# Attention in a fused kernel: the row maxima of a head computed in units of 512, 384 and 256 + 128 keys instead of 512, 384 + 128 and 256

**Trace summary.** The page is one execution under the profiler, slowest core; times in us unless marked ns, Lnnn a source line. Parts: engine busy times, 40 slices in busy tenths (PEclk is TensorE's granted clock), DMA queues, the critical chain, the costliest instruction groups (busy, mean ns, idle before and its releaser), DMA issues.

```text
span 1186.0 us, 18691 instructions
## 1 busy us (share of the span) xinstructions
PE 877.8 (74%) x5472; PEld 517.4 (44%) x5473; DVE 683.2 (58%) x2537; ACT 498.5 (42%) x1104; POOL 428.7 (36%) x497
## 2 busy tenths in 40 slices
PE   4678875687588880498732897988889888945987
PEld 4555554446355550376610222333333333323766
DVE  4733433775643347555551777777777787164543
ACT  4322221505122211765400146656556566657652
POOL 1055553300265542410134455474563622233100
PEclk9989998795699995699855559989889899767998
DMA  5711112002011112000003430321311300000002
GB/s 148 223 37 36 38 35 67 24 0 71 19 41 37 36 28 71 0 1 0 1 0 53 54 51 14 48 42 15 56 27 30 55 3 3 1 1 0 1 1 72
DMA packets 53405, 42.69 MB, mean 36 GB/s; under 512 B 9862, under 2 KB 48723, under 8 KB 53329
## 3 DMA queue, kind: packets, MB, share of 16 engines
q1 hardware_dynamic: 46784, 31.74, 13.3%
q0 software_dynamic: 4992, 9.32, 3.0%
q10 hardware_dynamic: 1552, 0.70, 0.2%
HBM read 18.27 MB, written 11.40 MB: 25 GB/s over the span
## 4 chain that ended last, share of the span: by engine, by line
PE 51%; DVE 18%; issue 11%; ACT 6%; DMA 4%; POOL 3%; another core or an unknown queue 3%; DVEq 2%; SPq 1%; ACTq 1%; POOLq 0%
PE psum L1383 7%; PE psum L1345 4%; PE psum L768 4%; PE psum L1367 4%; PE psum L754 4%; PE psum L1313 3%; PE psum L1169 3%; PE psum L717 2%; DMA arena<-xhat_rows,gather_row 2%; PE psum L1132 2%; PE psum L1141 2%; DVE cst L1453 2%; ACT arena L1548 2%; DVE half_stats L439 2%
## 5 line engine op out<-in xcount | busy, mean ns | idle before, releaser
L1453 DVE CUSTOM_DVE_ANT_0 cst<-psum,rot 128x512 bf16<-128x512 f32 (+3 forms) x512 | 227.9, 487 | 92.8 <-PE psum L1345 87.0
L1548 ACT ACTIVATE arena<-psum 128x1024 f32<-128x1024 f32 (+1 forms) x192 | 167.6, 884 | 119.1 <-PE psum L1367 116.8
L1345 PE MATMUL psum<-arena 48*128 48x512 bf16 (+3 forms) x512 | 139.0, 344 | 73.6 <-DVE row_max L1453 37.1
L650 DVE TENSOR_SCALAR arena<-psum,gate_b1T 128x128 f32<-128x128 f32 x312 | 88.0, 344 | 150.4 <-PE psum L759 69.2
L1367 PE MATMUL psum<-arena 51*128 51x512 bf16 (+3 forms) x512 | 131.9, 330 | 3.6 <-ACT arena L1548 2.5
L806 POOL DMA_INDIRECT arena<-xhat_rows,gather_row x78 | 75.9, 972 | 155.9 <-DVE scatter_row L638 131.4
L1634 POOL TENSOR_SCALAR_AFFINE_SELECT arena<-arena 128x384 f32<-128x384 f32 x128 | 63.7, 521 | 164.5 <-ACT arena L1548 164.5
L1345 PEld LDWEIGHTS psum<-arena 48*128 48x128 bf16 x512 | 42.9, 99 | 165.6 <-DVE row_max L1453 116.4
L812 POOL DMA_INDIRECT result_rows<-arena,scatter_row x78 | 77.9, 998 | 98.4 <-DVE arena L658 82.3
L1383 PE MATMUL psum<-arena 128*32 128x512 f32 (+3 forms) x1024 | 107.7, 523 | 2.4 <-POOL arena L1637 2.4
L754 PE MATMUL psum<-arena 128*128 x156 | 90.5, 663 | 21.4 <-ACT arena L690 12.9
(11 more groups left out here) (252 smaller groups left out, 1736.3 us busy)
## 6 DMA issues: line engine op xcount, KB each, us to landing
arena<-cut SPq DMA_DIRECT2D x192, 64.0 KB
xhat_rows<-xh SPq DMA_DIRECT2D x16, 256.0 KB, 2.3
arena<-result_rows SPq DMA_DIRECT2D x8, 512.0 KB, 6.1
x<-in_L_attn_x SPq DMA_DIRECT2D x4, 512.0 KB, 7.7
arena<-in_L_ffn_w SPq DMA_DIRECT2D x1, 2048.0 KB, 9.3
out<-x SPq DMA_DIRECT2D x4, 512.0 KB, 3.2
arena<-xhat_rows,gather_row POOLq DMA_INDIRECT x78, 2.5
result_rows<-arena,scatter_row POOLq DMA_INDIRECT x78
```

Of the source, the lines that this page charges most:

```text
L650: last = nc.vector.tensor_scalar(hidT[:, k % 2, c, :], bank[4 + k % 2][:, c * P:c * P + P], b1T[:, bass.ds(e * FC + c, 1)], 0.0, ALU.add, ...
L1345: mm = pe.matmul(to[:, col:col + (k + 1) * P], q_stack[b % STACKS][rows, h, k * P:k * P + P], k_stack[b % STACKS][rows, h, 0:(k + 1) * P], ...
L1453: last = nc.vector.tensor_tensor_reduce(masked_scores[:, number % 2, col:col + n_keys], frm[:, col:col + n_keys], mask[:, S - n_keys:], 1. ...
L1548: nc.scalar.activation(to, frm, ACT.Exp, scale=DH ** -0.5).then_inc(s["prob"], 1)
```

**Timings so far.**

| | before |
|---|---|
| median of 3 runs | 1188.74 us (1185.46 to 1192.91) |
| profiled execution | 1187.77 us |
| its span in the trace | 1186.0 us, mean granted TensorE clock 0.842 |
| TensorE matmul busy | 877.8 us (74%) |
| VectorE busy | 683.2 us (58%) |
| ScalarE busy | 498.5 us (42%) |
| GpSimd busy | 428.7 us (36%) |
| chain that ended last | PE 51%, DVE 18%, issue 11%, ACT 6% |
| masked maxima, line 1453, all forms | 512 instructions, 227.9 us busy, 92.8 us of idle time before them |
| matmuls of the maxima, line 1345 | 512 instructions, 139.0 us busy, 73.6 us of idle time before them |
| matmuls of the exponents, line 1367 | 512 instructions, 131.9 us busy, 3.6 us of idle time before them |

**Reference program.**

```python
q, k, v = (to_heads(q), to_heads(k), to_heads(v))       # 16 heads, dh = 8
q = _apply_rope(q, cos, sin)
k = _apply_rope(k, cos, sin)
scores = jnp.einsum('bhqd,bhkd->bhqk', q, k) * scale
causal = jnp.tril(jnp.ones((S, S), dtype=bool))          # S = 512
scores = jnp.where(causal, scores, jnp.finfo(scores.dtype).min)
attn = jax.nn.softmax(scores, axis=-1)
out = jnp.einsum('bhqk,bhkd->bhqd', attn, v)
```

**Patch.** The block of 128 keys (k = 0) moves from the second unit to the third, behind the block of 256 keys (k = 1). In TensorE's program the second unit then ends with the 384-column matmul, the 256-column matmul takes the place of the 128-column one ahead of `side(i, hh, 1)`, and the 128-column matmul takes the place behind it and ends the third unit. VectorE reads 512, then 384, then 256 and 128. The 128-column block goes to columns 384 to 511 of its bank as before.

```diff
-            MAX_UNITS = ((3,), (2, 0), (1,))
+            MAX_UNITS = ((3,), (2,), (1, 0))
@@ tensor, the loop over heads
                         side(i, hh, 0)
                         if mx:
-                            maxima(i, hh, 1, 2, False)
+                            maxima(i, hh, 1, 2, True)
                         if ex and hh % 2:
                             exponents(i - 1, hh - 1, 2, False)
                         if ex:
                             exponents(i - 1, hh, 3, True)
                         if mx:
-                            maxima(i, hh, 1, 0, True)
+                            maxima(i, hh, 2, 1, False)
                         side(i, hh, 1)
                         if mx:
-                            maxima(i, hh, 2, 1, True)
+                            maxima(i, hh, 2, 0, True)
                         if ex and hh % 2:
                             exponents(i - 1, hh, 2, True)
                         side(i, hh, 2)
```

**After the run.** Slower: a run takes 9.7% more time than it did.

| | before | after |
|---|---|---|
| median (10 runs each) | 1191.6 us (1185.46 to 1198.55) | 1316.48 us (1300.83 to 1334.13) |
| ratio to before, 95% interval | | 1.0968 [1.0919, 1.1017] |
| profiled execution, its span | 1187.77 us, 1186.0 us | 1314.93 us, 1313.1 us |
| mean granted TensorE clock of the span | 0.842 | 0.759 |
| TensorE matmul busy | 877.8 us | 986.3 us |

The kernel became 9.7% slower. VectorE works about as long as before; TensorE's same 5472 matmuls are busy for 108.5 us more.

What follows compares the result with a forecast made beforehand. In the attention TensorE was the longer of the TensorE-VectorE pair, waiting only 32.2 us for maxima. New waits of 7 x 12 x 0.42 us = 35 us, less about 5 us, gave net +30 us: 1219 us, range 1196 to 1244.

Steps and rivals of the forecast that it cites:

- what moves: 256-column matmul, now ahead of the sums, waits for the 512-key read: 1.2 us lost in the head shown.
- the other end of the loop: VectorE's 1.4 us of reads after the sums, against about 1.0 us of TensorE matmuls: 0.4 us a head.
- the waits: TensorE's waits for maxima: 35 us new, about 5 us back at the next head's 512-column matmul, net +30 us.
- the step from waits to time: Net +30 us of TensorE waits taken as added kernel time: 1219 us, range 1196 to 1244 us.
- the other side: VectorE's 28.6 us idle before the 256-key block falls, TensorE's slack absorbs the wait: about 1174 us; faster by over 1%: 0.06.

**Why the prediction was wrong in size and right in direction and place.**

**The main cause.** The change makes TensorE wait for VectorE's read of the 512 keys ahead of the sums and jobs, where it waited behind them before. TensorE works in program order, so work that was ready stands behind the wait. With these waits TensorE's clock, granted at a mean of 0.83 of full speed over the attention before, is granted at 0.63. The same 2420 matmuls of the stage were busy for 450.7 us in place of 343.1. That is 107.7 of the 125 us that the stage grew; TensorE's idle time grew by 17.4 us. Three runs show the wait to be what sets it off. With the 256-column matmul put back behind the sums, the rest of the change kept, the kernel took 1208.2 us in place of 1316.5. With TensorE's program as changed, but VectorE's read of the 512 keys cut to 128 of them, 0.4 us less in each head, it took 1203.5 us. With the kernel before and nothing but such a wait added, it took 1253.5 us in place of 1192.2, with the clock of the stage at 0.75. That is about half of the loss; the rest came with the new units, about 48 us of it with the third unit split around the sums.

**Right: what moves.** The prediction said that nothing is added or removed, and that the loss comes from the 256-column matmul, which would stand ahead of the sums and wait there. Its waits went from 22.3 to 54.9 us. For one head it forecast a wait of 1.2 us; the head in the same place of a body showed 1.21 us.

**Right in kind, not in size: the other end of the loop.** It said that the third unit (256 and 128 keys), complete only behind the sums, tightens the loop, and priced this at 0.4 us a head, against an estimate of 1.0 us of matmuls for which it shows no row. With both matmuls of that unit ahead of the sums the kernel took 1268.6 us, so its late end is worth about 48 us of the loss, but only together with the wait: with both behind the sums the unit is as late, and the kernel only 1.2% slower than before.

**Near: the waits.** It forecast 35 us of new waits and 5 us given back, 30 us net. TensorE's waits for maxima went from 37.1 to 65.8 us, 28.7 us net; the 512-column matmul gave back 9.6 us (10.5 to 0.9). That the net came so near is in part luck: the prediction had the waits at the clock of the kernel before, and the measured ones are those at 0.63. At 0.84, with the shortened read, there were 51.3 us of them in a kernel that took 1203.5 us.

**Wrong: the step from waits to time.** The prediction added 30 us of waits to the time and priced every matmul as before; its upper bound was 1244 us. The time was 1316.5 us. The missing term, put at nothing without a reason, is the clock: about 34% of the stage stood at the 1.2 GHz level before, about 74% after, and the same matmuls were busy for 107.7 us more. The changed kernel's rows of 20 us show the lower level even where TensorE hardly idles:

```profile
920.00:940.00 20.00, 19.19 (x85) 5.74 (x83) 7.94 (x33) 7.99 (x12) 2.88 (x6) 0.51 0.00 1
1080.00:1100.00 20.00, 19.14 (x102) 6.45 (x94) 9.23 (x42) 8.52 (x12) 4.06 (x9) 0.50 0.01 2
```

and the kernel before the upper level at less busy time (PE busy is the third number, the granted clock the third from the end):

```profile
860.00:880.00 20.00, 16.83 (x128) 6.55 (x127) 15.50 (x56) 11.15 (x16) 12.21 (x14) 1.00 0.02 7
```

Read in pieces of 1 us, the clock of the kernel before fell twelve times after its first rise in the stage, eleven times for 2 to 6 us and once, near the end, for 17 us. In the changed kernel it fell ten times, once for 2 us and nine times for 12 to 95 us, the longest with TensorE busy for 88 of the 95:

```profile
1049.00:1144.00 95.00, 88.00 (x454) 28.52 (x458) 46.63 (x206) 39.15 (x51) 17.58 (x39) 0.50 0.01 2
```

So the clock did not fall more often; it came back later. At the lower level the matmuls fill much of the time, and the row of waits looks small for what was lost.

**Wrong: the other side.** The strongest way to a faster kernel was that VectorE's idle time before the 256 keys falls, because that block comes earlier in TensorE's program (the 1174 us named for it came without a sum). VectorE waits for the end of a unit, not for its first block, and the third unit still ends behind the sums, which now start later: that idle time went from 31.8 us to 138.9 us over the stage.

The Trainium skill, in "TensorE: Matmul & The Clock Gate", section "A second HAM failure mode: psum-queue depth-cycling", describes a kernel that cycles through PSUM banks, whose small idle times between groups of matmuls make the clock switch between its two levels, with the throughput lost to that. This case agrees: one added wait per head took the clock of the stage from 0.83 to 0.75. The Trainium skill says on the same page, section "What's actually happening", that the lower level is the default and that activity lifts it. The runs agree in that with 672 added matmuls over the whole array the stage ran at 0.86 in place of 0.63; but from 1080 to 1100 us the changed kernel's TensorE was busy for 19.14 of 20 us at 0.50.

**What stays open.** Why the clock does not come back in the changed kernel by itself. Total idle time does not tell: over the stage TensorE was idle for 73.9 us at 0.75 with the added wait, and for 72.3 us at 0.63 in the changed kernel. 256 matmuls over 48 rows in the place of the wait left the time within its uncertainty; 672 over 48 rows brought the clock to 0.77 and over 128 rows to 0.86. Matmuls on the two row halves that ran at the same time before and one after the other now would fit, but no run isolated them, and busy time multiplied by clock leaves little room for many of them: 285 us before, 284 us in the changed kernel.

**What to carry to other kernels.**

On an engine that works in program order, put the instruction that must wait for another engine behind work that is ready; moving a 256-column matmul from behind such work to ahead of it, and a 128-column one the other way, cost 9.7% here, and with both behind it 1.2%. When a change adds waits to TensorE, give the granted clock a term of its own in the sum: take from the stage's rows how much stands at the upper level, since that part can lengthen (343.1 us of matmuls became 450.7 us here as the mean clock went from 0.83 to 0.63). Splitting a unit around a long block gives the engine that awaits it nothing sooner where, as here, it waits for the unit's last matmul: VectorE's idle time before the 256 keys grew from 31.8 to 138.9 us.

**What had not been expected of the hardware.**

Work that does nothing made a kernel faster: with 672 more matmuls of 128 rows the changed kernel took 1.060 times the time of the kernel before in place of 1.097, with the mean granted clock of the span at 0.854 in place of 0.759. The clock falls in the kernel before too, twelve times in the stage, but there for 2 to 6 us in all but one case; in the changed kernel one such stretch lasted 95 us. And the same 256 more matmuls over 48 rows cost 19 us in the kernel before and nothing measurable in the changed one.
